# Two graph layers on one core: node tiles in order of their edge count, in units of four message steps, with the dense stages run between them

### Which function is being tuned?

```python
N, D, E = 1250, 512, 40000            # nodes, features, edges; dst is sorted, dense at the low nodes
def reference(x, src, dst, ...):
    # layer 0: attention over edges, then 8 experts (top 2), both with residual and norms
    x = x + gat(layernorm(x))         # out[dst] += h[src] * alpha, 8 heads of 64
    x = x + moe(layernorm(x))
    # layer 1: relations over edges, feed-forward, then a nibble calculator on each node
    h_all = einsum("nd,rdf->nrf", layernorm(x), rel_W) + rel_b     # 4 relations
    agg = segment_sum(h_all[src, type], dst) / max(deg, 1)
    h = ln1(x0 + x0 @ self_W + self_b + agg);  x = x + ln2(h + gelu(h @ W1 + b1) @ W2 + b2)
    return x + nibbles(layernorm(x))
```

### Which lines change?

Tiles hold 125 nodes and are taken by ascending number of steps; a tile's steps are padded to units of four, so that 88 units (352 steps) always suffice. The preparation computes rank, start and shift of each tile and places indices, destinations and weights by matmuls with a selection matrix. One PSUM window is left: after each unit ScalarE copies it to the tile's place and multiplies it by 0 or 1 (`KEEP`). The two message stages and the four dense stages become two blocks, written out in full without loops. In each, the work of a pair of tiles is cut into phases, and phase k of pair g runs after unit `FIRST[g] + k`; the phases of neighbouring pairs overlap, and those of the last pair follow the last unit. Node rows are fetched and stored by indirect DMA, relation weights are loaded for each pair (two buffers), and the normed rows go to the second layer through DRAM.

```diff
-SLOTS = 16
+WN = 125
+NW = N // WN
+UNIT = 4
+UNITS = (NB + NW - 1 + NW * (UNIT - 1)) // UNIT
+NS = UNITS * UNIT
...
-        messages(nc, m, "m0", m.IDX0, m.h_rows, True, load_experts)
-        experts(nc, m)
-        relations(nc, m)
-        messages(nc, m, "m1", persistent(m)[0], m.rel_rows, False, load_ffn)
-        ffn(nc, m)
-        nibbles(nc, m)
+        first_layer(nc, m)
+        second_layer(nc, m)
...
+            dve.scalar_tensor_tensor(KEY, UN, 16.0, m.iota_f[:, 0:NW], ALU.mult, ALU.add)
+            dve.tensor_tensor(LT, KEY.unsqueeze(2).to_broadcast(square), KEY.unsqueeze(1).to_broadcast(square), ALU.is_gt)
+            dve.tensor_reduce(RK, LT, AX.X, ALU.add)
...
+            pe.wait_ge(steps_ready, 1)
+            pe.matmul(PS[5][R, 0:NS], m.ones[:, R], DB[:, 0:NS], start=True, stop=True).then_inc(steps_ps, 1)
...
+            for h in range(H):
+                for k in range(3):
+                    ins = pe.matmul(PS[h][:, 0:NS], SE[R, h, k * P:(k + 1) * P], SEL[R, k, :], start=(k == 0), stop=(k == 2))
+                ins.then_inc(w_ps, 1)
...
+FIRST = [UNITS * GT * (g + 1) // NW - 1 for g in range(NG)]
+SLOTS = 11
+SLOTS2 = 13
+LEAD = 6
+def phases(u, low, high):
+    return [(g, u - FIRST[g]) for g in range(NG) if low <= u - FIRST[g] <= high]
...
+EXPERTS_AT = 8
+HIDDEN_AT = {0: 0, 1: 1}
+HIDDEN_AT.update({2 * n - 1: n for n in range(2, NEXP)})
+OUTPUT_AT = {2 * n + 2: n for n in range(NEXP - 1)}
+OUTPUT_AT[2 * NEXP - 1] = NEXP - 1
+LAST_AT = EXPERTS_AT + 2 * NEXP
+OUT_NORM = LAST_AT + 1
+REL_T = OUT_NORM + 5
+REL_AT = REL_T + GT
+RELS = GT * NREL
+HIGH1 = REL_AT + RELS
...
+        # first_layer, GpSimd
+            for s in range(NS):
+                if s >= SLOTS:
+                    pool.wait_ge(step_done, s - SLOTS + 1)
+                pool.indirect_dma_start(G[:, s % SLOTS, :], None, m.h_rows,
+                                        bass.IndirectOffsetOnAxis(ap=IDX0[:, s:s + 1], axis=0)).then_inc(m.g_ld[s % SLOTS], 16)
+                if s >= LEAD and (s - LEAD) % UNIT == UNIT - 1:
+                    pieces(done)
+                    done += 1
+        # VectorE
+            for u in range(END):
+                if u < UNITS:
+                    for s in range(u * UNIT, (u + 1) * UNIT):
+                        message(s)
+                if 1 <= u <= NW + 2:
+                    relation_rows(u - 2)
+                for g, k in phase(u):
+                    related(g, k)
+                    collect(g, k)
+                    route(g, k)
+                    attention(g, k)
+        # ScalarE, after each unit
+                    act.wait_ge(step_done, (u + 1) * UNIT)
+                    act.copy(m.ACC.rearrange("p a d -> p (a d)")[:, bass.ds(slots[u % 8] * AW, AW)].rearrange("p (b x) -> p b x", b=2), SUMS)
+                    act.activation(SUMS, SUMS, ACT.Copy, scale=KEEP[:, u:u + 1])
+                    act.drain().then_inc(kept, 1)
+        # TensorE
+            for u in range(END):
+                if u < UNITS:
+                    if u:
+                        pe.wait_ge(kept, u)
+                    for s in range(u * UNIT, (u + 1) * UNIT):
+                        message(s)
+                for g, k in phase(u):
...
+                    if e in HIDDEN_AT:
+                        hidden(g, HIDDEN_AT[e])
+                    if e in OUTPUT_AT:
+                        output(g, OUTPUT_AT[e])
...
+                    elif 0 <= i < RELS:
...
+                        if i:
+                            pe.wait_ge(rel_used, g * RELS + i)
+                        for b in range(KD):
+                            ins = pe.matmul(TB[:, :], XR[:, b, j * P:(j + 1) * P], WR[n % 2][:, b, :], start=(b == 0), stop=(b == KD - 1))
+                        ins.then_inc(rel_ps, 1)
...
+# second_layer has the same loops with its own phases:
+FEED_AT = 3
+FEED_HIDDEN = {0: 0, 1: 1, 3: 2, 5: 3}
+FEED_OUTPUT = {2: 0, 4: 1, 6: 2, 7: 3}
+FEED_NORM = FEED_AT + 8
+NIB_AT = FEED_NORM + 4
+HIGH2 = NIB_AT + 10
+SELF_AT = 5
+            sp.dma_start(WS, t["L1_gnn_self_W"].rearrange("(k p) f -> p k f", p=P)).then_inc(self_ld, 16)
+            sp.dma_start(XA.rearrange("p g k n -> p g (k n)"), m.xt_slots.rearrange("g p x -> p g x")).then_inc(self_ld, 16)
+            sp.dma_start(m.RES[:, :, :], m.x_slots.rearrange("w p d -> p w d")).then_inc(self_ld, 16)
```

More of the change, by code:

```diff
@@ L34 @@
 NG = NT // GT
+TOK = GT * P
 W2N = GT * P
@@ L834, in _, with row @@
             act.wait_ge(m.consts, 2)
-            for i in range(NT):
+            def row(i):
                 act.wait_ge(h_ps, i + 1)
@@ L919, in _ @@
             pe.wait_ge(sc_read, SCB)
-            pe.wait_ge(tabp_ready, 1)
-            pe.transpose(PS[2][0:3, 0:P], TABP, m.ident[:, :]).then_inc(small_ps, 1)
+            for n, of in enumerate((src_f, idx1_f, dst_f)):
+                for k in range(3):
+                    ins = pe.matmul(PS[2 + n][:, 0:NS], of[R, k * P:(k + 1) * P], SEL[R, k, :], start=(k == 0), stop=(k == 2 and n < 2))
+                if n == 2:
+                    ins = pe.matmul(PS[2 + n][:, 0:NS], m.ones[:, :], DW[:, 0:NS], start=False, stop=True)
+                ins.then_inc(idx_ps, 1)
             row_product(6)
@@ L1120, with counts, __init__, views @@
+def counts(low, high, at):
+    order = [(g, k) for u in range(FIRST[-1] + high + 1) for g, k in phases(u, low, high) if k in at]
+    return {gk: n + 1 for n, gk in enumerate(order)}
 class Norms:
-    def __init__(self, m, tag):
-        self.m = m
+    def __init__(self, m, tag, low, high, at):
+        self.m, self.low, self.high, self.at = m, low, high, at
         self.var_ready, self.rstd_ready = m.sem(tag + "_var_ready"), m.sem(tag + "_rstd_ready")
-    def stats(self, dve, n, tiles):
-        m = self.m
+        self.count = counts(low, high, at)
+    def views(self, g):
+        s = slice(g % 2 * GT, g % 2 * GT + GT)
+        return self.m.stats[:, s, :], self.m.mv[:, s, :], self.m.sd[:, s], self.m.rstd[:, s]
+    def stats(self, dve, g, tiles):
+        st, mv, _, _ = self.views(g)
@@ new lines, in wait, with apply, affine @@
+    def wait(self, dve, g, k):
+        dve.wait_ge(self.rstd_ready, self.count[g, k])
+    def apply(self, dve, g, out, x):
+        _, mv, _, rstd = self.views(g)
+        for j in range(GT):
+            dve.tensor_scalar(out[j], x[j], mv[:, j, 0:1], rstd[:, j:j + 1], ALU.subtract, ALU.mult)
+        dve.drain()
+    def affine(self, dve, g, out, x, scale, shift):
+        _, mv, _, rstd = self.views(g)
+        for j in range(GT):
+            dve.scalar_tensor_tensor(out[j], x[j], mv[:, j, 0:1], scale, ALU.subtract, ALU.mult)
+        dve.drain()
+        for j in range(GT):
+            dve.scalar_tensor_tensor(out[j], out[j], rstd[:, j:j + 1], shift, ALU.mult, ALU.add)
+        dve.drain()
@@ new lines, in relation @@
+            def relation(n):
+                sp.dma_start(WR[n % 2], t["L1_gnn_rel_W"][n % NREL].rearrange("(k p) f -> p k f", p=P)).then_inc(wr_ld[n % 2], 16)
+            relation(0)
+            relation(1)
+            for g in range(NG):
+                sp.wait_ge(xr_ready, g + 1)
+                for j in range(GT):
+                    sp.dma_start(m.x_slots[g * GT + j], S[:, j, :]).then_inc(spill_dr, 16)
+                sp.wait_ge(xr_sb, (g + 1) * GT)
+                sp.dma_start(m.xt_slots[g], XR.rearrange("p k n -> p (k n)")).then_inc(spill_dr, 16)
+                for i in range(RELS):
+                    n, j = divmod(g * RELS + i, GT)
+                    sp.wait_ge(rel_used, g * RELS + i + 1)
+                    to = m.rel_rows.rearrange("(w p r) f -> w r p f", p=WN, r=NREL)
+                    sp.dma_start(to[g * GT + j, n % NREL], STG[0:WN, i % 4, :]).then_inc(rows_dr[i % 4], 16)
+                    if j == GT - 1 and n + 2 < NG * NREL:
+                        sp.wait_ge(rel_ps, g * RELS + i + 1)
+                        relation(n + 2)
@@ new lines, in _, with pieces @@
+            for r in range(4):
+                sp.wait_ge(rows_dr[r], 16 * NG * RELS // 4)
+            sp.wait_ge(spill_dr, 16 * NG * (GT + 1))
+        @block.gpsimd
+        def _(pool):
+            def pieces(u):
+                for g, k in phase(u):
+                    if k == LOW1:
+                        if g:
+                            pool.wait_ge(xg_free, g)
+                        for j in range(GT):
+                            pool.indirect_dma_start(XG[:, j, :], None, t["x"],
+                                                    bass.IndirectOffsetOnAxis(ap=NODE[:, g * GT + j:g * GT + j + 1], axis=0)).then_inc(xg_ld, 16)
+                    if k in ROOTS1:
+                        norms.roots(pool, g, k)
+            done = 0
+            for s in range(NS):
[6 more added lines that the diff above has]
+                    done += 1
+            for u in range(done, END):
+                pieces(u)
@@ new lines, in attention @@
+            def attention(g, k):
```

(275 more changed lines are left out.)

1426 lines of the change are left out of this document (565 added, 861 removed).

### Where does the old version spend its time?

How to read it: one execution, slowest core, us unless ns; L and a number is a source line. 1 busy time by engine, 2 the same in 40 slices (tenths; PEclk the granted TensorE clock), 3 DMA queues, 4 the chain that set the end, 5 groups by cost and what they waited for, 6 DMA issues and landing times. The chain is left out here.

```text
span 1884.5 us, 22335 instructions
## 1 busy us (share of the span) xinstructions
PE 1570.0 (83%) x5652; PEld 906.7 (48%) x5653; DVE 937.4 (50%) x2080; ACT 174.9 (9%) x344; POOL 678.2 (36%) x769
## 2 busy tenths in 40 slices
PE   3578687888888499999979996889988888995996
PEld 2564465655556366565644442333332226662553
DVE  5699577777776466565533223232232234663002
ACT  2301100000000111111110000000000002210111
POOL 3510577777774000000000006777777740000000
PEclk9589799999999699999989998999999998996555
DMA  6251788877774000000013116877777740000001
GB/s 209 63 182 57 248 263 259 254 213 213 213 213 140 2 0 0 0 0 0 0 67 134 67 67 220 258 209 211 210 209 211 210 120 3 0 0 0 0 0 54
DMA packets 82863, 225.25 MB, mean 120 GB/s; under 512 B 20020, under 2 KB 26228, under 8 KB 81309
## 3 DMA queue, kind: packets, MB, share of 16 engines
q0 software_dynamic: 51456, 168.94, 30.7%
q1 hardware_dynamic: 27560, 50.79, 7.6%
q10 hardware_dynamic: 3806, 5.01, 0.8%
HBM read 207.28 MB, written 17.41 MB: 119 GB/s over the span
## 5 line engine op out<-in xcount | busy, mean ns | idle before, releaser
L1085 PE MATMUL PSA<-arena 128*128 x1968 | 669.9, 477 | 132.9 <-DVE arena L1010 83.1
L1085 PEld LDWEIGHTS PSA<-arena 128*128 128x128 f32 x1968 | 345.8, 192 | 452.4 <-issue 419.4
L993 POOL DMA_INDIRECT arena<-rel_rows,arena x313 | 296.0, 946 | 142.0 <-issue 77.1
L1010 DVE TENSOR_SCALAR arena<-PSA,arena 128x128 f32<-128x128 f32 x656 | 225.4, 348 | 240.1 <-PE PSA L1085 239.1
L993 POOL DMA_INDIRECT arena<-h_rows,XSTU x313 | 296.5, 947 | 119.4 <-PE PSA L1085 62.4
L1005 DVE TENSOR_TENSOR arena<-arena,PSA 128x520 f32<-128x520 f32 x313 | 217.5, 695 | 90.3 <-DMA arena<-h_rows,XSTU 84.1
L1150 POOL TENSOR_TENSOR sd<-mv,eps 128x2 f32<-128x2 f32 x40 | 7.8, 196 | 625.1 <-DVEq L1135 625.1
L1402 PE MATMUL PSA<-arena 128*128 128x512 f32 x320 | 147.4, 605 | 7.8 <-ACTq L1362 7.8
L1393 PE MATMUL PSA<-XSTU,arena 128*128 128x256 f32 x640 | 152.2, 395 | 0.0
L1532 PE MATMUL PSA<-arena,XSTU 128*128 128x512 f32 x320 | 140.4, 600 | 8.6 <-ACTq L1503 5.0
L1393 PEld LDWEIGHTS PSA<-XSTU,arena 128*128 128x128 f32 x640 | 127.1, 199 | 31.3 <-issue 14.3
(11 more groups left out here) (325 smaller groups left out, 1211.8 us busy)
## 6 DMA issues: line engine op xcount, KB each, us to landing
rel_rows<-arena SPq DMA_DIRECT2D x10, 1024.0 KB, 3.8
arena<-qt SPq DMA_DIRECT2D x16, 585.0 KB
arena<-in_L_ffn_W SPq DMA_DIRECT2D x16, 512.0 KB, 5.4
arena<-h_rows,XSTU POOLq DMA_INDIRECT x313, 3.7
arena<-rel_rows,arena POOLq DMA_INDIRECT x313, 3.7
arena<-in_L_gnn_rel_W SPq DMA_DIRECT2D x4, 1024.0 KB, 11.0
arena<-in_L_gnn_W SPq DMA_DIRECT2D x8, 512.0 KB, 5.2
h_rows<-arena SPq DMA_DIRECT2D x10, 260.0 KB, 2.0
```

Source lines behind the costliest of these rows:

```text
L993: pool.indirect_dma_start(g_row(r), None, table, bass.IndirectOffsetOnAxis(ap=IDX[:, b:b + 1], axis=0)).then_inc(g_ld[r], 16)
L1010: dve.tensor_scalar(OH[:, r % RO, :], ROW, DSTS[:, bass.ds(i * SLOTS + r, 1)], None, ALU.is_equal).then_inc(oh_ready, 1)
L1085: ins = pe.matmul(PSA[:, bass.ds(bank * (1024 // B_UNIT) + q * 512, SPAN)], OH[:, r % RO, :], G[:, bass.ds(slot * (H * (HD + 1)) + q * SPA ...
```

### How long did it take before?

| what | value |
|---|---|
| device time | 1889.76 us (1888.54 to 1891.11) |
| the profiled execution | 1886.28 us, its span in the records 1884.5 us, granted clock 0.903 |
| TensorE (PE) busy | 1570.0 us, 83% |
| VectorE (DVE) busy | 937.4 us, 50% |
| GpSimd (POOL) busy | 678.2 us, 36% |
| ScalarE (ACT) busy | 174.9 us, 9% |

### Faster or slower?

The kernel now needs 2.4% less time.

The changed kernel takes 1845.57 us (1841.7 to 1847.78), the kernel before on the same chip 1890.18 us; the ratio is 0.9763, with a 95% interval of 0.9743 to 0.9782. The kernel is 2.4% faster. The profiled execution took 1844.21 us, its span is 1842.4 us.

What follows compares the result with a forecast made beforehand. Gathers bound the message stages and TensorE nearly everything else, so dense matmuls would fill gather waits. First layer 15 worse, preparation 10 more, second layer 62 better: about 40 faster, 1850 us, between 1755 and 1945.

Steps and rivals of the forecast that it cites:

- Gathers set the pace of the message stages, and TensorE has room there.: Both message stages before: GpSimd issues a gather every 1.25 us and waits for nobody; a first-layer TensorE step needs about 1.0 us.
- A copy and rescale of about 1.7 us that only bare units pay.: Between units: ScalarE's added copy and rescale, about 1.7 us, is covered by nothing while no group is ready.
- 5.3 forecast: First layer after: each of 22 units without experts takes 5.3 us, 118 us in all.
- The first layer takes 887 us before.: First layer of the kernel before: runs from 235 to 1122 us, 887 us in all.
- 900 us by the forecast: First layer after: bare units 118, 66 filled units 593 and a tail about 190, so 900 us, 15 worse.
- Index preparation costs 10 us more.: Preparation ahead of the first layer: the changed kernel's index work costs 10 us more.
- The second layer shrinks from 762 to 700 us.: Second layer: units 125 and 475, tail 95, start 5, so 700 us for 762, 62 better.
- The slow stretch of the nibbles: Nibbles run at a granted clock of 0.50 before; leaving that gives much of the second layer's 62 us gain.
- The way to slower: VectorE in order holds up TensorE.: VectorE's message steps and norms precede the next unit; 1 us more in each of 150 units gives about 1950 us.

### Why was the prediction right in its total and wrong in its parts?

The forecast was 1850 us, 40 faster, with 15 lost in the first layer, 10 in the preparation and 62 won in the second. Measured were 1845.6 us and 44.6 faster, with 56 won in the first layer, 25 lost in the preparation and only 10 won in the second (first gathers at 198.8 and 1139.8 us before, 223.6 and 1108.2 after). The total came out near because the misses cancel; that is luck.

**The main cause of the gain is that dense TensorE work and message steps now fill each other's waits.** With only the place of the dense pieces changed (and one drain of VectorE added), all behind the last unit, the same kernel took 2087.5 us, 242 more than with them in between and 197 more than the kernel before. With every pair 18 units later it took 1899.2 us, 53.7 more. From the first gather on, TensorE is idle for 428 us without overlap and for 221 with it. Of this, the message steps' waits for ScalarE's copy are 222 us without overlap and 61 with it, and the waits for VectorE ahead of the nibbles 78 and 16; new waits behind VectorE take part of it back. TensorE's busy time, on the same passes, is 39 us shorter with overlap. A unit with no dense piece, a bare unit, starts every 5.06 us (second layer) or 5.14 us (first), the time of four steps plus 1.36 us of copy and rescale and just above that of four gathers 1.26 us apart; in a unit with a dense piece the four steps take 3.4 to 3.5 us and no wait is left.

**The gain is a fifth of the overlap, because the rewriting around it costs four fifths.** Against the kernel before, the version without overlap loses 27 us in the preparation, 54 and 62 us in the message stages and 20 and 43 us in the dense stages of the profiled executions. In the message stages, 39 more gathers at 1.26 us would be 49 us of each, an estimate. Steps that no edge needs are paid for too: with 84 units in place of 88 the kernel took 1794.7 us, 51 less.

Step by step:

- *Gathers set the pace of the message stages, and TensorE has room there.* Right of the kernel before: its gathers start 1.25 to 1.26 us apart on average, and TensorE is idle for 68 and 56 us of the two message stages. In the changed kernel a bare unit is set by its four steps and the copy instead, just above the gathers' 5.04 us: a second rescale after each unit lengthened its wait from 1.36 to 2.10 us and cost 52.9 us.
- *A copy and rescale of about 1.7 us that only bare units pay.* Right in kind: 1.36 us was measured, a bare unit came to 5.14 us for 5.3 forecast, and where dense pieces stand between the steps no such wait is shown.
- *The first layer takes 887 us before.* This is the step that failed most. The stage ran from 198.8 to 1139.8 us, 941 us; both ends had been put wrong, the first 36 us late and the second 18 us early. The layer after, 900 us by the forecast, took 884.6 (the units 686 for 711, the tail behind the last message step 199 for 190), so a loss of 15 was forecast (its own 900 less 887 is 13) where 56 were won.
- *Index preparation costs 10 us more.* It cost 25. About 10 have come by the end of the table look-ups (149.9 us for 140.0), whose first matmul waits for VectorE until 93.96 us, for 83.12 before. At the end, the weights are placed by 48 passes of matmul with a selection matrix, 16.55 us, where 24 transposes took 4.46:

```profile
205.21 16.55 PE L961 MATMUL PSA<-X,ROWS 105*128 105x352 f32 x48 [7.43 <-DVEq L834]
```

- *The second layer shrinks from 762 to 700 us.* It shrank from 744.7 to 734.2. The 762 was 17 too high; the units and the start of the stage took 627 us for 605, the tail behind the last message step 107 for 95. The slow stretch of the nibbles, from which much of the gain was to come, is left only in part: the earlier pairs run theirs between steps at full clock, but the last pair's stand alone again: from 1806 to 1818 us the granted clock is 0.50, and a pass of 512 columns takes about 1.0 us there for 0.5 between the steps. The first row is two passes of that tail, the second the same line amid the units of the changed kernel:

```profile
1811.37 2.08 PE L1923 MATMUL PSA<-XSTU,arena 128*128 128x512 f32 x2 [0.79 <-ACTq L1847]
```

```profile
1359.99 1.02 PE L1923 MATMUL PSA<-XSTU,arena 128*128 128x512 f32 x2
```

- *The way to slower: VectorE in order holds up TensorE.* It is there, at about half of the 150 us that it was given. TensorE's waits behind VectorE in the first layer and in the second after the change (us in total, times, longest):

```profile
PE PSA L1409 <- DVE arena L1191: 39.6, 12, 9.6
```

```profile
PE PSA L1873 <- issue: 32.5, 9, 5.0
...
PE PSA L1873 <- DVE ROWS L1670: 9.3, 4, 4.3
```

Of the 39.6 us, 9.6 are the start of the stage; 20.6 more fall between 316 and 368 us, where the first pair's first phases meet the message steps. VectorE waits there for the copy of the unit that it has just fed (2.99 us, until 328.38), or for the square root of the norm that GpSimd computes (5.07 us, until 319.50), and only then weighs the next rows. The second layer's nine "issue" waits are the same: each ends about 0.45 us after VectorE has started the next one-hot. Ahead of four of them VectorE waits for the copy, ahead of five for GpSimd's root. In one of them VectorE starts on the pair's sum at 1346.30 us after a wait for the copy, and the next one-hot comes at 1349.52:

```profile
1346.30 1.41 DVE L1689 SCALAR_TENSOR_TENSOR ROWS<-X,arena,RES 128x512 f32<-128x512 f32 x2 [6.07 <-ACTq L1825]
1347.79 1.28 DVE L998 BATCH_NORM_STATS2 stats<-ROWS 128x6 f32<-128x512 f32 x2
1349.15 0.25 DVE L1001 BATCH_NORM_AGGREGATE mv<-stats 128x2 f32<-128x6 f32 x2
1349.52 1.12 DVE L1670 TENSOR_SCALAR ROWS<-PSA,arena 128x128 f32<-128x128 f32 x4
```

In the second layer's dense stage, which loses 43 us without overlap, TensorE waits 77.7 us for VectorE ahead of the nibbles, for 24.4 in the kernel before, and is busy 19 us less; what the nibbles alone cost was not tried apart. Nor was a second PSUM window, which would take the copy out of the bare units. With gathers 1.26 us apart it would gain about 0.1 us of a bare unit (5.14 or 5.06 us to 5.04), an estimate.

### What carries over to other kernels?

Overlap is worth the waits that it fills on both sides: those of the bare steps (1.64 us of a unit here) and those inside the work that is put between them (15.5 us ahead of each pair's nibbles). Read both from the wait list of a version without overlap, and set against them what the new form costs with no overlap at all, above all padding and extra preparation. Cut the time before and after at the same events of the trace, such as the first gather of a stage, and never at a round number; two ends that were off by 36 and 18 us turned the sign of a term here. Moving only the place of the work, with everything else as it is, separates the two parts in one run.

### What did the runs show of the hardware that was not expected?

A small added pause can cost more than its length. Bare units with a wait of 1.36 us between bursts of 3.77 us kept a granted clock of 1.00; with a second rescale the wait was 2.10 us, and part of the bursts then took 5.46 us at a mean clock of 0.69, so 0.74 us of added wait came with up to 1.69 us of slower matmuls. The changed kernel shows it too: after a wait of 5.00 us behind VectorE, eight passes of the second layer took 5.37 us at 0.68 (from 1226.33 us), where bare units take 3.71 at 1.00.
